# Softmax steps of one head and two key tiles, one visit of maxima per round, one PSUM bank for projections

## The chip, the cores and the metric

The kernel runs on one core of one Trainium2 chip. The time is that of the device for one execution, in microseconds (us); each is the median of some runs. The engines of the core are TensorE (PE in the profile; PEld is its weight load), VectorE (DVE), ScalarE (ACT), GpSimd (POOL) and SyncE (SP, which here only issues DMAs).

## What is computed

A block of attention over 16 images of 512 channels and 1024 positions (cut from the reference):

```python
xn = group_norm(xf, gamma, beta)                                   # 32 groups
qkv = jnp.einsum('oc,bct->bot', w_qkv, xn) + b_qkv[None, :, None]
w = jnp.einsum('bct,bcs->bts', q, k)                               # 8 heads of 64 channels, q and k scaled
w = jax.nn.softmax(w.astype(jnp.float32), axis=-1)
out = jnp.einsum('bts,bcs->bct', w, v)
h = jnp.einsum('oc,bct->bot', w_proj, h) + b_proj[None, :, None]
return (xn + h).reshape(b, c, *spatial)
```

Matrices are float32. The kernel splits each operand into a high and a low float16 part and sums three products (high x high, high x low, low x high).

## The kernel before

A batch image is worked on in four phases (p = 0 to 3), one for each pair of heads; g = 4 b + p numbers them over the batch. A phase has 16 softmax steps s, two in each of 8 rounds r: s = 2r and 2r + 1. Before the change a step takes one half of the queries (512, u = s // 8), one key tile (128) and both heads. All engines run the same rounds, each with its own list, and meet by semaphores.

- **PE** (`phase`, L908): in each half round it computes the scores of a step (`score`, L869: two matmuls a head, K = 128 and K = 65, 512 columns), a maximum visit (`max_pass`, L851), the weighted sum of the step two before (`weigh`, L884: 16 matmuls with the high part of the weights, then 8 with the low part, 64 or 65 columns each), and half a projection tile (`three`, L784: 6 matmuls of 512 columns). A projection tile is a piece of q or k of the phase after next (`qk_project`), of v for the next image (`v_project`) or of the output of the image before (`out_project`); `tile_kind` (L229) says which: rounds 0 to 3 are q and k, rounds 4 to 7 output in p = 0 and 1 and v in p = 2 and 3.
- **Maxima**: the softmax subtracts an upper row maximum, taken from the high parts alone. A visit multiplies, for 128 queries and 512 keys, each of two heads (64 channels each, so partitions 0 to 63 and 64 to 127) into a bank of `side`; DVE reduces both banks (`max_reduce`, L644). Sixteen visits make the maxima of a phase; `max_combine` (L649) joins the halves, PE turns the result (`max_turn`, L864), DVE scales it (`max_finish`, L654) and SP's DMA lays it into a row of `q_main`.
- **ACT**: for each step exp from PSUM into `p32` (`numerators`, L512) and its float16 part `ph` (L519); the high part of each q, k or v tile (`qk_high` L491, `v_high` L496); `read_half` (L525) takes the finished sums of both heads out of `o_acc`, twice a phase, in rounds 0 and 4; in p = 1 also the high part of the normalised image (L530).
- **DVE**: the low part `pl` of twelve steps in sixteen (L668), the low part of tiles (`qk_lower` L620, `v_lower` L626) and the output sum (`add_output` L632), the maxima, and in p = 0 the statistics of the next image.
- **POOL**: `pl` of steps 1, 5, 9, 13 (L372), group norm's affine form and application in p = 1, the division by the row sums (`finish_half`), the residual.

PSUM has eight banks: `sc`, `side`, `proj` and `o_acc` have two each. `p32` has two buffers, so the exp of step s waits for `pl` of step s - 2; `sc` is written anew when its exp is done. With two banks in `proj` a tile may start when the tile two before is read (`bank_free`, L818). PE's order in a round before:

```python
score(b, p, 2 * r, start)
max_pass(g + 1, p + 1, 2 * r + 2)        # in round 7: max_turn(g + 1)
weigh(b, p, 2 * r - 2, vpar)
tile(b, p, r, 0, first, last)
score(b, p, 2 * r + 1, start)
max_pass(g + 1, p + 1, 2 * r + 3)        # in round 7: max_pass(g + 2, p, 0)
weigh(b, p, 2 * r - 1, vpar)
tile(b, p, r, 1, first, last)            # in round 7: and max_pass(g + 2, p, 1)
```

The first and the last image are written out, the 14 between run in a loop of seven turns of two images.

Of the kernel before, what the change touches and what calls it, by code (L numbers as in the profile page):

```python
# [36 lines left out]
def attention_block_kernel(nc, x, gamma, beta, w_qkv_t, b_qkv, w_proj_t, b_proj, out):  # L37
# [11 lines left out]
    with ctx:  # L49
# [47 lines left out]
        max_part = sb("max_part", [P, KT, 2, 2], f32)  # L97
# [34 lines left out]
        acc = o_acc[:, 0, :]  # L132
# [47 lines left out]
        max_combined = sem("max_combined")  # L180
# [29 lines left out]

        def wait_low(engine, g, s):
            mine = sum(t in POOL_STEPS for t in range(s + 1))
            if s in POOL_STEPS:
# [135 lines left out]
        def _(pool):  # L349
# [18 lines left out]
            def low_numerators(g, s):  # L368
                pool.wait_ge(ph_done, g * STEPS + s + 1)
# [58 lines left out]
            def phase(b, p, vpar, first, last):  # L428
# [23 lines left out]
                if p == 2 and last:  # L452
                    for c in range(CT):
# [30 lines left out]
            finish_half(B * PAIRS - 1, 1)  # L484

        @block.scalar
        def _(act):
            def qk_high(g, p, n):
                i, a = n // 2, n % 2
                act.wait_ge(qk_summed, QK * g + n + 1)  # L490
                nc.scalar.activation(nat_h[:, p % 2, i, a * HALF:(a + 1) * HALF], proj[:, n % 2, :], ACT.Identity,  # L491
                                     bias=bq16[:, i * CT + p:i * CT + p + 1]).then_inc(qk_hi, 1)

            def v_high(b, vpar, st):
                act.wait_ge(v_summed, VB * b + st + 1)
                nc.scalar.activation(vh[:, vpar, st, :, 0:D], by_head(proj[:, st % 2, :]), ACT.Copy).then_inc(v_hi, 1)  # L496
# [35 lines left out]
            def phase(b, p, vpar, first, last):  # L532
# [3 lines left out]
                for r in range(KT):  # L536
# [27 lines left out]
            for n in range(2 * QK):  # L564
                qk_high(n // QK, n // QK, n % QK)
            for st in range(KT - 1):
                v_high(0, 0, st)
# [11 lines left out]
            read_half(B * PAIRS - 1, 1)  # L579

        @block.vector
        def _(dve):
# [19 lines left out]
            def gn_center(nb):  # L602
                dve.wait_ge(gmean_summed, nb + 1)
                nc.vector.tensor_copy(gmean[:, :], side[:, 0, 0:CT]).then_inc(gmean_copied, 1)
# [7 lines left out]
            def gn_var(nb):  # L612
                dve.wait_ge(gvar_summed, nb + 1)
                nc.vector.tensor_scalar(var_eps[:, :], side[:, 0, 0:CT], EPS, None, ALU.add).then_inc(var_eps_done, 1)

            def qk_lower(g, p, n):
# [4 lines left out]
                    out=nat_l[:, p % 2, i, half], in0=proj[:, n % 2, :], scalar=bq16[:, i * CT + p:i * CT + p + 1],  # L621
                    in1=nat_h[:, p % 2, i, half], op0=ALU.add, op1=ALU.subtract).then_inc(qk_low, 1)

            def v_lower(b, vpar, st):
                dve.wait_ge(v_hi, VB * b + st + 1)
                nc.vector.tensor_tensor(vl[:, vpar, st, :, :], by_head(proj[:, st % 2, :]), vh[:, vpar, st, :, 0:D],  # L626
                                        ALU.subtract).then_inc(v_low, 1)

            def add_output(bo, a, j):
                dve.wait_ge(out_summed, OB * bo + CT * a + j + 1)  # L630
                dve.wait_ge(resid_done, OB * bo + CT * a + j + 1)
                nc.vector.scalar_tensor_tensor(out=stage[:, j, :], in0=proj[:, j % 2, :], scalar=1.0 / (WS * WS),  # L632
# [16 lines left out]
            def max_combine(g):  # L649
                dve.wait_ge(max_reduced, (g + 1) * STEPS)  # L650
                nc.vector.tensor_tensor(max_all[:, :, :].rearrange("p h n -> p n h"), max_part[:, :, 0, :],
                                        max_part[:, :, 1, :], ALU.max).then_inc(max_combined, 1)

            def max_finish(g, start=False):  # L654
# [3 lines left out]
                nc.vector.tensor_scalar(max_row[:, :], side[0:2 * KT, 1, 0:P], -1.0 / MS, None,  # L658
                                        ALU.mult).then_inc(max_scaled, 1)

            def low_numerators(g, s):
                if s in POOL_STEPS:
# [8 lines left out]
            def invert(g, u):  # L671
                dve.wait_ge(half_read, 2 * g + u + 1)
# [4 lines left out]
            def phase(b, p, vpar, first, last):  # L677
# [5 lines left out]
                for r in range(KT):  # L683
                    if r > 0:
                        low_numerators(g, 2 * r - 1)
                    elif not start:
                        low_numerators(g - 1, STEPS - 1)
                    if r == KT - 1 and has_next:
                        max_finish(g + 1)
                    if r > 0:  # L690
# [3 lines left out]
                    else:  # L694
                        v_lower(b, vpar, KT - 1)
                    if norm and r == KT - 2:
                        dve.wait_ge(stats_done, 2 * CT * (b + 2))
                    if r < KT - 1 and has_next:
                        max_reduce(g + 1, 2 * r + 2)
                    if norm and r == KT - 2:  # L700
                        gn_aggregate(b + 1)
                        gn_center(b + 1)
                    if norm and r == KT - 1:
                        gn_var(b + 1)
# [5 lines left out]
                    if r < KT - 1 and has_next:  # L710
                        max_reduce(g + 1, 2 * r + 3)
                    if r == KT - 1 and has_second:
                        max_reduce(g + 2, 0)
                        max_reduce(g + 2, 1)
# [315 lines left out]
```

## Time and profile before

| | us |
|---|---|
| median of 3 runs | 3567.37 (3566.65 to 3567.57) |
| profiled execution, its own time | 3565.37 |
| its span | 3563.6 |
| PE busy | 3444.5 (97%) |
| DVE busy | 2780.2 (78%) |
| ACT busy | 2503.6 (70%) |
| POOL busy | 1539.6 (43%) |

A line of the profile names the source line, the engine, what is written and read, and its shapes (partitions x elements). Matmuls are pipelined and the ends of matmuls are modelled, so their distance is read from start to start. "x2" joins instructions that follow without a gap. The number in square brackets is the idle time of the engine before the instruction, and the name behind the arrow what ended it.

### The profile page before, as it was taken

Reading aid. Unit: us, or ns where it says so; the run is one execution under the profiler, and the core shown is the slowest. Engines: PE = TensorE matmul, PEld = TensorE weight load, DVE = VectorE, ACT = ScalarE, POOL = GpSimd, SP = SyncE. Lnnn points to the kernel's source line nnn. Section 1 sums busy time; section 2 is a strip of 40 time slices with the busy share of each in tenths; the row PEclk is TensorE's granted clock in tenths of the full one; section 3 lists DMA queues with packets and bytes.
Section 4 is the critical chain, followed back from the end, with each engine's and each line's share of the span. In section 5 each row is a group of like instructions: output and inputs, shape, how many; then the busy total and the mean of one; then the engine's idle time right before and its main releaser. Section 6 shows DMA issues by size and latency. Waiting matters only on the chain.

```text
span 3563.6 us, 93522 instructions
## 1 busy us (share of the span) xinstructions
PE 3444.5 (97%) x37040; PEld 1780.2 (50%) x37040; DVE 2780.2 (78%) x2846; ACT 2503.6 (70%) x2633; POOL 1539.6 (43%) x1026
## 2 busy tenths in 40 slices
PE   5999999999999999999999999999999999999998
PEld 2445555545555455554555455554555545555554
DVE  6877878778787788877787787777877878787775
ACT  2776777767777677776777677676776767767766
POOL 2343536335353443534435254353533526345344
PEclk9999999999999999999999999999999999999999
DMA  2222231232422323213232222223122231241221
GB/s 89 63 52 69 76 84 55 55 83 66 81 62 50 103 53 74 76 34 102 61 69 78 58 76 61 70 75 82 55 58 79 68 82 55 55 97 53 56 78 43
DMA packets 249877, 243.77 MB, mean 68 GB/s; under 512 B 159296, under 2 KB 159296, under 8 KB 249408
## 3 DMA queue, kind: packets, MB, share of 16 engines
q1 hardware_dynamic: 249408, 237.36, 26.5%
q8 instruction: 314, 5.14, 0.6%
q14 instruction: 155, 1.27, 0.1%
HBM read 69.22 MB, written 33.55 MB: 29 GB/s over the span
## 4 chain that ended last, share of the span: by engine, by line
PE 85%; DVE 7%; issue 4%; ACT 3%; POOL 1%; DMA 0%; DVEq 0%; SPq 0%; ACTq 0%; POOLq 0%
PE proj L789 11%; PE proj L790 11%; PE proj L791 11%; PE sc L880 10%; PE sc L881 10%; PE o_acc L895 9%; PE side L860 9%; PE o_acc L903 6%; PE o_acc L897 6%; DVE max_part L646 4%; ACT ph L519 1%; ACT p L512 1%; DVE stats L596 1%; DVE pl L668 1%; POOL pl L372 0%
## 5 line engine op out<-in xcount | busy, mean ns | idle before, releaser
L512 ACT ACTIVATE p<-sc 128x1024 f32<-128x1024 f32 x1024 | 1048.1, 1024 | 816.6 <-PE sc L881 781.3
L372 POOL TENSOR_TENSOR pl<-p,ph 128x1024 f16<-128x1024 f32 x256 | 547.0, 2137 | 1909.4 <-ACT ph L519 1885.6
L646 DVE TENSOR_REDUCE max_part<-side 128x2 f32<-128x1024 f32 x1024 | 1245.5, 1216 | 110.2 <-PE side L860 108.3
L668 DVE TENSOR_TENSOR pl<-p,ph 128x1024 f16<-128x1024 f32 x768 | 1115.9, 1453 | 244.6 <-ACT ph L519 212.3
L519 ACT ACTIVATE ph<-p 128x1024 f16<-128x1024 f32 x1024 | 1081.0, 1056 | 39.4 <-PE o_acc L903 2.8
L880 PE MATMUL sc<-q_cross,k_cross 128*128 128x512 f16 x2048 | 779.8, 381 | 30.0 <-issue 18.4
L881 PE MATMUL sc<-q_main,k_main 65*128 65x512 f16 x2048 | 781.3, 381 | 0.0
L895 PE MATMUL o_acc<-vh,ph 128*128 128x65 f16 x8192 | 640.0, 195 | 0.6 <-ACT ph L519 0.6
L895 PEld LDWEIGHTS o_acc<-vh,ph 128*128 128x128 f16 x8192 | 522.5, 98 | 224.9 <-issue 212.4
L897 PE MATMUL o_acc<-vl,ph 128*128 128x64 f16 x8192 | 632.1, 194 | 0.0
L897 PEld LDWEIGHTS o_acc<-vl,ph 128*128 128x128 f16 x8192 | 532.8, 98 | 2.9
L860 PE MATMUL side<-nat_h 64*128 64x512 f16 x2048 | 400.2, 387 | 33.6 <-DVE max_part L646 32.2
L903 PE MATMUL o_acc<-vh,pl 128*128 128x65 f16 x8192 | 418.1, 193 | 3.3 <-POOL pl L372 2.3
L789 PE MATMUL proj<-xh,wq_h 128*128 128x512 f16 x1024 | 391.4, 382 | 0.0
L790 PE MATMUL proj<-xl,wq_h 128*128 128x512 f16 x1024 | 390.8, 382 | 0.0
L791 PE MATMUL proj<-xh,wq_l 128*128 128x512 f16 x1024 | 390.5, 381 | 0.0
L620 DVE SCALAR_TENSOR_TENSOR nat_l<-proj,bq,nat_h 128x512 f16<-128x512 f32 x256 | 190.9, 746 | 206.4 <-ACT nat_h L491 206.4
L880 PEld LDWEIGHTS sc<-q_cross,k_cross 128*128 128x128 f16 x2048 | 204.3, 100 | 275.1 <-issue 35.8
L860 PEld LDWEIGHTS side<-nat_h 64*128 64x128 f16 x2048 | 97.9, 92 | 478.4 <-issue 367.6
L903 PEld LDWEIGHTS o_acc<-vh,pl 128*128 128x128 f16 x8192 | 319.4, 97 | 3.9 <-POOL pl L372 2.4
L881 PEld LDWEIGHTS sc<-q_main,k_main 65*128 65x128 f16 x2048 | 200.9, 98 | 229.4 <-issue 1.6
L491 ACT ACTIVATE nat_h<-proj,bq 128x512 f16<-128x512 f32 x256 | 175.4, 685 | 83.7 <-PE proj L791 83.7
(83 smaller groups left out, 3400.5 us busy)
## 6 DMA issues: line engine op xcount, KB each, us to landing
x_sb<-x SPq DMA_DIRECT2D x64, 512.0 KB, 6.2
stage<-x SPq DMA_DIRECT2D x120, 256.0 KB, 4.6
y<-stage SPq DMA_DIRECT2D x120, 256.0 KB, 2.0
q_cross<-nat_h SPq DMA_DIRECT2D x128, 128.0 KB, 2.3
q_cross<-nat_l SPq DMA_DIRECT2D x128, 128.0 KB, 2.5
k_cross<-nat_l SPq DMA_DIRECT2D x128, 128.0 KB, 2.4
k_cross<-nat_h SPq DMA_DIRECT2D x128, 128.0 KB, 2.3
q_main<-nat_h SPq DMA_DIRECT2D x128, 128.0 KB, 2.4
```

The lines of the kernel that those rows point to most:

```text
L512: nc.scalar.activation(p32[:, s % 2, :, :], sc[:, :, :], ACT.Exp, scale=1.0 / MS).then_inc(exp_done, 1)
L519: nc.scalar.activation(ph[:, s % RING, :, :], p32[:, s % 2, :, :], ACT.Copy).then_inc(ph_done, 1)
L646: nc.vector.tensor_reduce(max_part[:, m // 2, m % 2, :], side[:, :, :], axis=AX.X, op=ALU.max).then_inc(max_reduced, 1)
L668: nc.vector.tensor_tensor(pl[:, s % RING, :, :], p32[:, s % 2, :, :], ph[:, s % RING, :, :], ALU.subtract).then_inc(pl_done, 1)
L789: mm(bank, wh, mh, start=c == 0, stop=False)
L790: mm(bank, wh, ml, start=False, stop=False)
L860: last = mm(side[:, h, :], nat_h[h * D:(h + 1) * D, p % 2, 0, q0:q0 + P], nat_h[h * D:(h + 1) * D, p % 2, 1, k0:k0 + HALF], start=True, st ...
L880: mm(sc[:, h, :], k_cross[:, par, h, keys], q_cross[:, par, h, queries], start=True, stop=False)
L881: last = mm(sc[:, h, :], k_main[:, par, h, keys], q_main[:, par, h, queries], start=False, stop=True)
L895: mm(o_acc[:, h, n * OW:(n + 1) * OW], ph[:, s % RING, h, queries], vh[:, vpar, st, 2 * p + h, 0:OW], start=st == 0 and n == 0, stop=False ...
L897: mm(o_acc[:, h, n * OW:n * OW + D], ph[:, s % RING, h, queries], vl[:, vpar, st, 2 * p + h, :], start=False, stop=False, skip_group_check ...
L903: last = mm(o_acc[:, h, n * OW:(n + 1) * OW], pl[:, s % RING, h, queries], vh[:, vpar, st, 2 * p + h, 0:OW], start=False, stop=st == KT - ...
```

## The change

A step now takes one head, one half of the queries and two key tiles (`split(s)`: u = s // 8, h = (s // 4) % 2, key tiles 2 (s % 4) and the next). A head's sum is finished after four steps, so `o_acc` needs one bank, and ACT reads it four times a phase, 260 columns each. `side` gets the bank from `o_acc` and one from `proj`: one visit in each round, behind the score of the even step, makes the four products (two key halves, two heads) of a query tile, and one `tensor_reduce` over 2048 columns takes their maxima; `max_combine` goes. `proj` has one bank, so a tile waits for the tile before, and DVE's order puts the low part of the tile first in the round. `max_turn` moves to the end of round 6, the first visit for the phase after next (with its wait for `max_scaled`, which DVE's `max_finish` signals) behind the first score of round 7. The group norm's small matmuls move by half a round to a round. In the prologue and for the last output tiles the projections use the two banks of `sc`. In the last phase DVE does the `pl` that POOL did, and the division; the last image's residual moves from p = 2 to p = 0 and 1.

```diff
-        side = pb("side", [P, 2, HALF], f32)
-        proj = pb("proj", [P, 2, HALF], f32)
-        o_acc = pb("o_acc", [P, 2, HALF], f32)
+        side = pb("side", [P, 2, 2, HALF], f32)
+        proj = pb("proj", [P, HALF], f32)
+        o_acc = pb("o_acc", [P, HALF], f32)
...
+        def on_pool(g, s):
+            return s in POOL_STEPS and not (isinstance(g, int) and g == LAST)
...
+        def split(s):
+            return s // 8, (s // 4) % 2, 2 * (s % 4)
...
-                if p == 2 and last:
-                    for c in range(CT):
+                if p < 2 and last:
+                    for c in (2 * p, 2 * p + 1):
...
-            finish_half(B * PAIRS - 1, 1)
...
-            def read_half(g, u):
-                act.wait_ge(pv_done, g * STEPS + (u + 1) * KT)
+            def read_half(g, u, h):
+                act.wait_ge(pv_done, g * STEPS + 8 * u + 4 * h + 4)
...
-                nc.scalar.activation(att32[:, u, :, :, :].rearrange("t h n w -> t h (n w)"), o_acc[:, :, 0:QB * OW],
+                nc.scalar.activation(att32[:, u, h, :, :].rearrange("t n w -> t (n w)"), o_acc[:, 0:QB * OW],
                                      ACT.Copy).then_inc(half_read, 1)
...
                     if r == 0 and not start:
-                        read_half(g - 1, 1)
-                    if r == KT // 2:
-                        read_half(g, 0)
+                        read_half(g - 1, 1, 1)
+                    if r in (2, 4, 6):
+                        read_half(g, r // 6, (r // 2 - 1) % 2)
...
-            def max_reduce(g, m):
-                dve.wait_ge(max_tile, g * STEPS + m + 1)
-                nc.vector.tensor_reduce(max_part[:, m // 2, m % 2, :], side[:, :, :], axis=AX.X,
+            def max_reduce(g, n):
+                dve.wait_ge(max_tile, g * KT + n + 1)
+                nc.vector.tensor_reduce(max_all[:, :, n], side[:, :, :, :].rearrange("p h k t -> p h (k t)"), axis=AX.X,
                                         op=ALU.max).then_inc(max_reduced, 1)
...
                     if r > 0:
-                        low_numerators(g, 2 * r - 1)
-                    elif not start:
-                        low_numerators(g - 1, STEPS - 1)
-                    if r == KT - 1 and has_next:
-                        max_finish(g + 1)
-                    if r > 0:
                         tile_low(b, p, r - 1, vpar, first, last)
...
+                    if r == KT - 1 and has_next:
+                        max_finish(g + 1, start=False)
+                    if norm and r == KT - 1:
+                        gn_center(b + 1)
+                    if p == 1 and r == 0 and not last:
+                        gn_var(b + 1)
+                    if r > 0:
+                        low_numerators(g, 2 * r - 1)
+                    elif not start:
+                        low_numerators(g - 1, STEPS - 1)
...
-                        max_reduce(g + 1, 2 * r + 2)
+                        max_reduce(g + 1, r + 1)
+                    if r == KT - 1 and has_second:
+                        max_reduce(g + 2, 0)
...
+            def finish_last():
+                tt = nc.vector.tensor_tensor
...
+                tt(high, rows, inv, ALU.mult).then_inc(att_hi, 1)
...
-                elif r < 6:
-                    pe.wait_ge(qk_low, QK * (g + 2) + r - 1)
+                elif r < 5:
+                    pe.wait_ge(qk_low, QK * (g + 2) + r)
                 elif p < 2:
-                    pe.wait_ge(out_ready, OB * (b - 1) + CT * p + r - 5)
+                    pe.wait_ge(out_ready, OB * (b - 1) + CT * p + r - 4)
                 else:
-                    pe.wait_ge(v_low, VB * (b + 1) + key_tile(p, r) - 1)
+                    pe.wait_ge(v_low, VB * (b + 1) + key_tile(p, r))
...
-                for h in range(2):
-                    last = mm(side[:, h, :], nat_h[h * D:(h + 1) * D, p % 2, 0, q0:q0 + P],
-                              nat_h[h * D:(h + 1) * D, p % 2, 1, k0:k0 + HALF], start=True, stop=True)
+                for k in range(2):
+                    for h in range(2):
+                        last = mm(side[:, h, k, :], nat_h[h * D:(h + 1) * D, p % 2, 0, n * P:(n + 1) * P],
+                                  nat_h[h * D:(h + 1) * D, p % 2, 1, k * HALF:(k + 1) * HALF], start=True, stop=True)
                 last.then_inc(max_tile, 1)
...
-                if st == 0 and (u > 0 or not isinstance(g, int) or g > 0):
-                    pe.wait_ge(half_read, 2 * g + u)
+                if st == 0 and (s > 0 or not isinstance(g, int) or g > 0):
+                    pe.wait_ge(half_read, 4 * g + s // 4)
...
                     score(b, p, 2 * r, start)
+                    if p == 1 and r == 0 and not last:
+                        pe.wait_ge(var_eps_done, b + 2)
                     if r < KT - 1 and has_next:
-                        max_pass(g + 1, p + 1, 2 * r + 2)
-                    elif has_next:
-                        max_turn(g + 1)
+                        max_pass(g + 1, p + 1, r + 1)
+                    if norm and r == KT - 1:
+                        pe.wait_ge(gmean_copied, b + 2)
+                    if r == KT - 1 and has_second:
+                        max_pass(g + 2, p, 0)
...
-                    if r < KT - 1 and has_next:
-                        max_pass(g + 1, p + 1, 2 * r + 3)
-                    elif r == KT - 1 and has_second:
-                        max_pass(g + 2, p, 0)
...
-                    if r == KT - 1 and has_second:
-                        max_pass(g + 2, p, 1)
+                    if r == KT - 2 and has_next:
+                        max_turn(g + 1)
+                    if norm and r == KT - 2:
+                        gn_group_mean(b + 1)
+                    if norm and r == KT - 1:
+                        pe.wait_ge(max_reduced, (g + 2) * KT + 1)
+                        gn_group_var(b + 1)
```

## Rows read from the trace of the kernel before

**Rows 1.** The page, part 1: busy time, share of the span and instructions of each engine.

```profile
PE 3444.5 (97%) x37040; PEld 1780.2 (50%) x37040; DVE 2780.2 (78%) x2846; ACT 2503.6 (70%) x2633; POOL 1539.6 (43%) x1026
```

**Rows 2.** The waits of PE, whole span: in total, times, longest (us).

```profile
PE side L860 <- DVE max_part L646: 32.2, 82, 1.3
...
PE sc L880 <- issue: 18.4, 6, 3.4
```

**Rows 3.** The timeline, 2000 to 2004: start, duration (us), engine, line, out<-in [idle before <-releaser].

```profile
1999.75 0.38 PE L791 MATMUL proj<-xh,wq_l 128*128 128x512 f16 x1
1999.87 1.91 DVE L668 TENSOR_TENSOR pl<-p,ph 128x1024 f16<-128x1024 f32 x1
1999.96 0.38 PE L880 MATMUL sc<-q_cross,k_cross 128*128 128x512 f16 x1
...
2000.17 0.69 ACT L491 ACTIVATE nat_h<-proj,bq 128x512 f16<-128x512 f32 x1 [0.33 <-PE proj L791]
...
2000.62 0.38 PE L881 MATMUL sc<-q_main,k_main 65*128 65x512 f16 x1
...
2000.93 0.39 PE L860 MATMUL side<-nat_h 64*128 64x512 f16 x2
...
2001.25 0.20 PE L895 MATMUL o_acc<-vh,ph 128*128 128x65 f16 x1
...
2001.70 0.74 DVE L620 SCALAR_TENSOR_TENSOR nat_l<-proj,bq,nat_h 128x512 f16<-128x512 f32 x1
...
2001.98 0.38 PE L789 MATMUL proj<-xh,wq_h 128*128 128x512 f16 x1
...
2003.28 0.38 PE L880 MATMUL sc<-q_cross,k_cross 128*128 128x512 f16 x1
...
2003.49 1.21 DVE L668 TENSOR_TENSOR pl<-p,ph 128x1024 f16<-128x1024 f32 x1
```

**Rows 4.** The timeline, at the edge between two phases (p = 2 to p = 3).

```profile
1771.05 0.38 PE L881 MATMUL sc<-q_main,k_main 65*128 65x512 f16 x1
...
1771.55 1.02 ACT L512 ACTIVATE p<-sc 128x1024 f32<-128x1024 f32 x1 [0.78 <-PE sc L881]
...
1771.78 0.39 PE L860 MATMUL side<-nat_h 64*128 64x512 f16 x2 [0.34 <-DVE max_part L646]
```

**Rows 5.** The timeline of ACT, first steps of the phase before that edge.

```profile
1717.91 1.02 ACT L512 ACTIVATE p<-sc 128x1024 f32<-128x1024 f32 x1 [1.74 <-PE sc L881]
...
1721.64 1.02 ACT L512 ACTIVATE p<-sc 128x1024 f32<-128x1024 f32 x1 [1.54 <-PE sc L881]
1722.71 0.60 ACT L525 ACTIVATE att<-o_acc 128x520 f32<-128x520 f32 x1
1723.21 1.05 ACT L519 ACTIVATE ph<-p 128x1024 f16<-128x1024 f32 x1
```

**Rows 6.** The timeline of PE, two places of a first phase (p = 0).

```profile
1626.43 0.39 PE L860 MATMUL side<-nat_h 64*128 64x512 f16 x2 [0.32 <-DVE max_part L646]
...
1652.65 0.39 PE L778 MATMUL side<-mv,group_avg 128*128 128x4 f32 x2 [0.47 <-DVE mv L600]
```

**Rows 7.** Groups of instructions by line: count, busy us, mean ns, idle before <-releasers.

```profile
L646 DVE TENSOR_REDUCE max_part<-side 128x2 f32<-128x1024 f32 x1024 | 1245.5, 1216 | 110.2 <-PE side L860 108.3
L668 DVE TENSOR_TENSOR pl<-p,ph 128x1024 f16<-128x1024 f32 x768 | 1115.9, 1453 | 244.6 <-ACT ph L519 212.3 <-issue 19.2 <-PE o_acc L903 4.3
...
L626 DVE TENSOR_TENSOR vl<-proj,vh 128x512 f16<-128x512 f32 x128 | 87.1, 681 | 52.6 <-ACT vh L496 52.6
...
L658 DVE TENSOR_SCALAR max_row<-side 16x128 f16<-16x128 f32 x64 | 17.8, 278 | 88.8 <-PE side L866 88.8
```

**Rows 8.** Busy time by stretch: us, engines (instructions), PEclk (granted clock), DMA share, GB/s.

```profile
1609.20:1611.40 2.20, 2.20 (x7) 0.76 (x5) 2.20 (x4) 0.71 (x1) 0.00 (x0) 0.50 1.02 329
...
3458.56:3502.16 43.60, 35.25 (x478) 19.37 (x478) 34.85 (x32) 33.96 (x34) 28.78 (x14) 0.96 0.32 68
```

**Rows 9.** The timeline of POOL in the last batch's p = 2.

```profile
3475.64 11.32 POOL L455 TENSOR_SCALAR x_sb<-x_sb,bproj 128x1024 f32<-128x1024 f32 x4
```

More of the change, by code:

```diff
@@ L368, in low_numerators @@
             def low_numerators(g, s):
+                if not on_pool(g, s):
+                    return
                 pool.wait_ge(ph_done, g * STEPS + s + 1)
@@ L578, in _ @@
                 phase(B - 1, p, 1, False, True)
-            read_half(B * PAIRS - 1, 1)
+            read_half(LAST, 1, 1)
         @block.vector
@@ L620, in qk_lower, with v_lower @@
                 nc.vector.scalar_tensor_tensor(
-                    out=nat_l[:, p % 2, i, half], in0=proj[:, n % 2, :], scalar=bq16[:, i * CT + p:i * CT + p + 1],
+                    out=nat_l[:, p % 2, i, half], in0=bank[:, :], scalar=bq16[:, i * CT + p:i * CT + p + 1],
                     in1=nat_h[:, p % 2, i, half], op0=ALU.add, op1=ALU.subtract).then_inc(qk_low, 1)
-            def v_lower(b, vpar, st):
+            def v_lower(b, vpar, st, bank=proj):
                 dve.wait_ge(v_hi, VB * b + st + 1)
-                nc.vector.tensor_tensor(vl[:, vpar, st, :, :], by_head(proj[:, st % 2, :]), vh[:, vpar, st, :, 0:D],
+                nc.vector.tensor_tensor(vl[:, vpar, st, :, :], by_head(bank[:, :]), vh[:, vpar, st, :, 0:D],
                                         ALU.subtract).then_inc(v_low, 1)
@@ L719, in phase @@
                             gn_stats(b + 1, n)
+            def finish_last():
+                tt = nc.vector.tensor_tensor
+                rows = att32[:, 1, :, :, 0:D]
+                inv = inv_sum[:, 1, :, :].unsqueeze(3).to_broadcast([P, 2, QB, D])
+                high = att_qh[:, 1, :, :, :].rearrange("t n h d -> t h n d")
+                low = att_ql[:, 1, :, :, :].rearrange("t n h d -> t h n d")
+                dve.wait_ge(att_lo, 2 * LAST + 1)
+                dve.wait_ge(att_turned[1], TURNED * LAST)
+                dve.wait_ge(inv_done, 2 * LAST + 2)
+                tt(high, rows, inv, ALU.mult).then_inc(att_hi, 1)
+                dve.wait_ge(att_hi, 2 * LAST + 2)
+                tt(rows, rows, inv, ALU.mult).then_inc(att_scaled, 1)
+                dve.wait_ge(att_scaled, 2 * LAST + 2)
+                tt(low, rows, high, ALU.subtract).then_inc(att_lo, 1)
             for n in range(2 * CT):
@@ L792, in three, with qk_project @@
                 return last
-            def qk_project(g, p, n, part):
+            def qk_project(g, p, n, part, bank=proj):
                 i, a = n // 2, n % 2
@@ L797, in qk_project @@
                 half = slice(a * HALF, (a + 1) * HALF)
-                last = three(proj[:, n % 2, :], lambda c: (wq_h[:, c, cols], wq_l[:, c, cols]),
+                last = three(bank[:, :], lambda c: (wq_h[:, c, cols], wq_l[:, c, cols]),
                              lambda c: (xh[:, c, half], xl[:, c, half]), part)
@@ L801, in qk_project, with v_project @@
                     last.then_inc(qk_summed, 1)
-            def v_project(st, part):
+            def v_project(st, part, bank=proj):
                 pos = slice(st * P, (st + 1) * P)
-                last = three(proj[:, st % 2, :], lambda c: (xh[:, c, pos], xl[:, c, pos]),
+                last = three(bank[:, :], lambda c: (xh[:, c, pos], xl[:, c, pos]),
                              lambda c: (wq_h[:, c, 2 * C:3 * C], wq_l[:, c, 2 * C:3 * C]), part)
@@ L808, in v_project, with out_project @@
                     last.then_inc(v_summed, 1)
-            def out_project(a, j, part):
+            def out_project(a, j, part, bank=proj):
                 cols = slice(j * P, (j + 1) * P)
                 half = slice(a * HALF, (a + 1) * HALF)
-                last = three(proj[:, j % 2, :], lambda c: (wp_h[:, c, cols], wp_l[:, c, cols]),
+                last = three(bank[:, :], lambda c: (wp_h[:, c, cols], wp_l[:, c, cols]),
                              lambda c: (ah[:, c, half], al[:, c, half]), part)
@@ L956, in _ @@
                 for part in range(2):
-                    last = three(acc[:, j:j + 1], lambda c: (wp_h[:, c, cols], wp_l[:, c, cols]),
+                    last = three(o_acc[:, j:j + 1], lambda c: (wp_h[:, c, cols], wp_l[:, c, cols]),
                                  lambda c: (bv_h[:, c:c + 1], bv_l[:, c:c + 1]), part)
@@ L969, in _ @@
                             pe.wait_ge(v_low, k - 1 - 2 * QK)
+                    bank = sc[:, k % 2, :] if k < 2 * KT - 1 else proj
                     if k < 2 * QK:
[L971 removed]
+                        qk_project(k // QK, k // QK, k % QK, part, bank)
                     else:
[L973 to L975 removed]
+                        v_project(k - 2 * QK, part, bank)
+                    if 6 <= k < 14 and part == 1:
+                        max_pass(0, 0, k - 6)
                     if k == 14 and part == 1:
                         max_turn(0)
[L978 to L979 removed]
+                    if k == 15 and part == 1:
+                        max_pass(1, 1, 0)
+            pe.wait_ge(v_low, KT - 1)
             pe.wait_ge(bproj_ready, 1)
```

154 lines of the change are left out of this document (61 added, 93 removed).

## The prediction

> **What bounds the kernel now.** I read the engine shares first [rows 1]: PE is busy 97% of the span, DVE 78%, ACT 70%. PE's matmuls are drawn with modelled ends, so the share alone proves little; the waits of PE [rows 2] say more. DVE's maxima hold it up for 32.2 us in all, and the turns of the loop for 18.4 us, up to 3.4 us each, which the change doesn't touch. Then I read PE's own pace, from start to start [rows 3]. Half a round takes 2003.28 - 1999.96 = 3.32 us, and nothing in it is a wait for another engine: score 2000.62 - 1999.96 + 0.22 = 0.87; the maximum visit from there to 2001.25 = 0.41; weigh 0.73 (24 matmuls, to 2001.98); six projection matmuls 1.30, so 0.216 for 512 columns. A phase is 16 halves, 53.1 us, and measures 1771.55 - 1717.91 = 53.6 [rows 4, 5]. So PE's issue bounds the kernel, and the only things worth money are what PE issues and where it stands still.
>
> **What a visit costs.** Two matmuls of 512 columns, one on partitions 0-63 and one on 64-127, start together (x2 at 2000.93). The last score matmul starts at 2000.62; another of its kind would start 0.22 later, the visit starts 0.31 later: 0.09 for changing into the half-height array. From the visit's start to weigh's first matmul are 0.32, where 512 columns take 0.216 elsewhere: 0.10 for changing back. So 0.41 buys 0.216 of streaming.
>
> **Part 1, one visit per round.** Before: two visits in a round, 0.82 us. After: four matmuls in one visit. The unknown price is the second pair. No visit of before has one. Nearest rows: 0.216, if it streams right behind the first (as all 512-column matmuls of one kind do), or 0.32, if it waits as weigh does after a visit; it can't be below the 0.216 in which its half of the array is still streaming. I take 0.216, since both pairs use the array in the same way, so 0.63 per round and 0.195 saved. PE-bound rounds: 9 in the prologue, 60 phases of 8, and 16 in the last batch = 505; 505 x 0.195 = 98.5 us. With 0.32 it would be 0.09 x 505 = 46.
> The Trainium skill (TensorEngine Tiling (Array Packing), Key Properties) says that changing the tiling mode, "not just tile", drains TensorE. The two steps of 0.09 and 0.10 agree. By the same words a second pair in the same mode has no drain, which gives the first of the two sums; no row of before has such a pair.
>
> **Part 2, stalls that go.** At each phase's edge two visits follow one another, with one score between, and the second waits for DVE: L881 at 1771.05, visit at 1771.78, 0.73 where 0.31 is the rule, so 0.42, released by DVE's reduce [rows 4]. With one visit a round that pair is gone: 61 x 0.42 = 25.5. In the first phase of a batch DVE's statistics delay a reduce (visit at 1626.43, 0.32 idle; the drawn end of a matmul lies 0.16 behind the next free slot, less the 0.09 of the mode: 0.39), and the group mean waits for the aggregate at the end (0.47 + 0.16 = 0.63) [rows 6]. Both get the slack of half a round or more: 15 x 1.02 = 15. Sum 40.8.
>
> **Part 3, the stall that comes.** PE now makes the visit for the phase after next right behind score(14), where it must wait for max_scaled, and DVE puts tile_low(6) ahead of max_finish. Let 0 be the start of score(14); PE wants the visit at 0.97.
> In phases p = 2 and 3 tile 6 is a v tile, whose low part waits for ACT. The round is 6.44 long (below), max_turn adds 0.11 before score(14). The last matmul of score(13) starts at -2.36; exp 0.42 later (the lag of nat_h behind its last matmul, 1999.75 to 2000.17 [rows 3]) at -1.94; the new read_half 1.07 later at -0.87; a 520-wide one of 0.60 lets the next start after 0.50 [rows 5], so drawn ends overlap by 0.10; 260 wide, at exp's 1.02 for 1024 columns, it takes 0.38 and holds ACT 0.28: ph at -0.59; v_high 0.95 later (ph's 1.05 less 0.10) at 0.36; v_lower at 1.0; max_finish 0.60 later, 0.28 long [rows 7]: 1.88, PE goes on at 1.93. That is 0.96 per edge, 30 edges: 29 us. In p = 0 and 1 tile 6 is an output tile without ACT: DVE 0.1 to 0.7, max_finish to 1.0, the copy of the group mean to 1.1 in p = 0: 0.05 to 0.15 each, taken in the allowance below. I find no cover for the 0.96: PE has nothing else in its queue.
>
> **Part 4, one bank for projections.** Tile r may start when tile r - 1 is read by ACT and DVE; before, there was a whole round of slack. Round after, by the prices above: score 0 to 0.87, visit 0.97 to 1.50, weigh to 2.24, tile to 3.53, score to 4.41, weigh to 5.14, tile to 6.44. The last tile matmul before the round lies at -0.22; ACT may start at 0.20. ACT itself: exp of the odd step at 4.61, ph at 5.68, nat_h at 6.62 = 0.20 of the next round, or 0.48 where a read_half stands between. nat_l 0.70 later, at 1.2 in the worse case, 0.74 long [rows 3], and PE may go at 2.0, wanted at 2.24. An output tile is read by 0.9, a v tile with the read by 1.9. So the bank is free in time, with 0.24 to 1.3 us to spare, if DVE is free at 1.2.
> DVE per round: nat_l 0.66, two pl at 1.13 alone (1.21 at 2003.49 less 0.08, by which 1999.87 + 1.91 overlaps nat_l at 2001.70 [rows 3]), the reduce. A 2048-wide reduce isn't in the trace: 512 columns take 0.68 and 1024 take 1.216 [rows 7], so 2048 take 1.216 + 2 x 0.535 = 2.29 (bounds: 2.43, two old ones, and 2.2). Sum 5.1 of 6.44. A pl beside a busy POOL takes 1.9 (1999.87 [rows 3]; all have a mean of 1.453 [rows 7]); with two such 6.6, which ends 1.2 into the next round: just in time. POOL takes one pl in every odd round. In p = 0 three statistics (512 wide, so about 0.6 each) come in odd rounds: up to 6.6 as well. I allow 0.27 us a phase for what collides, p = 0 and 1 with their edges more than the others: 60 x 0.27 = 16 us (bounds 0 and 60 x 1.0, where each long DVE queue costs the 0.24 to 0.7 by which a slow pl makes it late).
>
> **Parts at no cost.** Steps of one head and two key tiles: the same 4 score and 24 weigh matmuls of the same shapes, so PE pays nothing. ACT reads o_acc four times a phase, 4 x 0.29 against 2 x 0.50 = +0.16 us a phase, hidden: ACT needs 2 x 2.1 + 0.7 + 0.15 of 6.44. The read follows the last weigh of a head, and the next head's weigh comes 3 us later. score(2r + 2) waits for exp(2r + 1), which ends at 5.63, wanted at 6.44; 0.8 of slack without the visit that covered it. max_combine goes (0.2, off the path). If ACT lost this slack, each round would pay its lateness.
>
> **Part 5, last batch and start.** In the last batch's p = 2 PE is busy 35.25 of 43.6 us [rows 8]; POOL's four residual operations of 11.32 us [rows 9] hold its pl back and everything behind it. They move to p = 0 and 1, two each, 5.7 us, where POOL has 12.9 us (two rounds) between two of its pl and its other work in p = 0 and 1 is short of that. What is next is ACT, 33.96 busy, and the edge: 37.5, so 6 gained. The last p = 3 has neither tiles nor visits and is bound by ACT, 2.1 a step; it stays. In the prologue max_finish comes one tile later, and the first scores wait for its DMA: +1. The finish on DVE lies beside output projections: 0.
>
> **Sum.** Profiled execution 3565.37 (span 3563.6): -98.5 - 40.8 - 6 + 29 + 16 + 1 = -99.3, so 3466. The median of the runs is 2.0 above the profiled one: 3468.
>
> **Rivals.** (a) The second pair waits for a drain, 0.32 instead of 0.216: +52, 3520. For it: no row shows a pair behind a pair. Against: matmuls of one kind follow at 0.216 everywhere.
> (b) The single bank becomes the bound: DVE or ACT delivers tile r - 1 late in nearly every round. From 0.2 us a round on (505 x 0.2 = 101) the gain is gone; at 0.25, 126, the time is 3594, slower than before. For it: two slow pl and a nat_l fill DVE to 6.6 of 6.44. Against: most pl are 1.2 long, and odd rounds have only one on DVE. A milder form, 0.1 a round, gives 3518.
> (c) The allowance and the edge stalls are too high, because DVE has pauses before to catch up in: without the 16 and half of the 29, 3437.
> (d) The new waits at the edge bring PE to half clock. At a turn of the loop PE waits up to 3.4 us [rows 2], and after one, at 1609.2 to 1611.4, the granted clock was 0.50, half of 2.4 GHz [rows 8]; six projection matmuls at twice 0.216 are 1.3 us lost. The edges' waits of 0.42 are not followed by it. 29 edges x 1.3 = 38: 3506. The Trainium skill (TensorE: Matmul & The Clock Gate, A second HAM failure mode: psum-queue depth-cycling) describes a kernel that lost its clock by short idle times while it cycled through banks; it would speak for this rival, and the trace so far doesn't agree, since 0.42 us at every edge left phases at 53.6.
> That the change makes fewer visits than it says is excluded by the code; only their price is open, and that is (a).
>
> **Chances.** Forecast 0.62 (3445 to 3492), (a) 0.13, (b) mild 0.08 and full 0.06, (c) 0.08, (d) 0.03. The range leaves out full (b) and half of (c): 3437 to 3530. 0.2% is 7 us, about what this kernel's timing can tell from no change. Faster 0.90, same 0.03, slower 0.07.
>
> **What the profile after would show.** In a visit, the second pair 0.22 behind the first, and weigh 0.32 behind the second (else (a)). A wait of PE's visit for max_row of 0.9 to 1.0 behind score(14) in p = 2 and 3 and nearly none in p = 0 and 1. No wait at the first projection matmul of a round (else (b), named with nat_l or vl). A reduce of 2.29 us. Phases of 51.6 us plus the edge. I am wrong if a half without a visit isn't 2.90 us: then PE isn't paced by its own issue there.

## The result and the profile after

The changed kernel takes 3435.27 us (median of 4 runs, 3430.96 to 3440.79) against 3567.01 before: ratio 0.963, 95% interval 0.962 to 0.965. The forecast was 3468 with a range from 3437 to 3530: the median lies 2 us below the lower end, 132 us gained where 99 were summed. Timed again (five runs) it took 3438.59, and the nine runs together have a median of 3437.8, just inside the range and still 30 us below the forecast. So the sign and most of the mechanism came out and the size did not.

The profiled execution took 3440.79 (before 3565.37). Its page, parts 1 and 5 (L654 is the reduce, L871 the visit), stands beside [rows 1, 7]:

```profile
PE 3328.4 (97%) x37040; PEld 1780.8 (52%) x37040; DVE 2631.3 (77%) x2277; ACT 2452.9 (71%) x2761; POOL 1525.2 (44%) x1019
...
L654 DVE TENSOR_REDUCE max_all<-side 128x2 f32<-128x2048 f32 x512 | 1169.5, 2284 | 67.1 <-PE side L871 66.9
```

PE issues the same 37040 matmuls in 125 us less, and the wider reduce takes 2.28 us where 2.29 were forecast. PE's waits, as [rows 2]:

```profile
PE side L871 <- DVE max_row L661: 27.3, 31, 0.9
...
PE sc L892 <- issue: 14.6, 6, 2.6
...
PE proj L800 <- DVE vl L634: 0.2, 1, 0.2
```

The reduce's 32.2 us are replaced by 27.3 for max_row, 31 times. Waits for the single projection bank sum to 0.2.

The timeline of one visit after, as [rows 3]: last score matmul, the visit (x4), weigh's first matmul, the tile's first matmul, and DVE's low part of the tile before.

```profile
1665.16 0.38 PE L893 MATMUL sc<-q_main,k_main 65*128 65x512 f16 x1
...
1665.47 0.60 PE L871 MATMUL side<-nat_h 64*128 64x512 f16 x4
...
1665.62 0.75 DVE L628 SCALAR_TENSOR_TENSOR nat_l<-proj,bq,nat_h 128x512 f16<-128x512 f32 x1 [1.89 <-ACT nat_h L499]
...
1666.01 0.20 PE L908 MATMUL o_acc<-vh,ph 128*128 128x65 f16 x1
...
1666.75 0.38 PE L800 MATMUL proj<-xh,wq_h 128*128 128x512 f16 x1
```

Into the visit 0.31, from its start to weigh 0.54. Over the 502 visits between a score and a weigh the medians are 0.312 into it, 0.226 from the first pair to the second, and 0.308 from there to weigh. nat_l ended at 1666.37 and PE wanted the bank at 1666.75: 0.38 to spare.

The edge in p = 2, as [rows 4]: the last matmul of score(14), tile 6's low part (which waits for ACT's vh), max_row and the visit.

```profile
1703.83 0.38 PE L893 MATMUL sc<-q_main,k_main 65*128 65x512 f16 x1
1704.09 0.69 DVE L634 TENSOR_TENSOR vl<-proj,vh 128x512 f16<-128x512 f32 x1 [1.13 <-ACT vh L504]
...
1704.70 0.27 DVE L661 TENSOR_SCALAR max_row<-side 16x128 f16<-16x128 f32 x1
...
1705.11 0.61 PE L871 MATMUL side<-nat_h 64*128 64x512 f16 x4 [0.90 <-DVE max_row L661]
```

1705.11 - 1703.83 = 1.28 where 0.31 is the rule: 0.97. The same place in p = 1, where tile 6 is an output tile:

```profile
809.47 0.38 PE L893 MATMUL sc<-q_main,k_main 65*128 65x512 f16 x1
...
809.52 0.27 DVE L661 TENSOR_SCALAR max_row<-side 16x128 f16<-16x128 f32 x1
...
809.93 0.61 PE L871 MATMUL side<-nat_h 64*128 64x512 f16 x4
```

That is 0.46, so PE loses 0.15 here, and 0.18 in p = 0 (0.49), though no wait is listed for either.

From the first exp of each phase, the time by stretch (us, worked out; the 14 images of the loop summed):

| | before | after | difference |
|---|---|---|---|
| up to the first exp | 92.3 | 91.7 | -0.7 |
| first image | 208.2 | 200.4 | -7.7 |
| 14 images, p = 0 | 777.6 | 735.8 | -41.8 |
| p = 1 | 751.3 | 722.1 | -29.2 |
| p = 2 | 751.0 | 734.9 | -16.1 |
| p = 3 (with the loop's turns) | 771.2 | 751.2 | -20.0 |
| last image | 185.3 | 175.9 | -9.4 |
| behind the last exp | 26.8 | 26.8 | 0.0 |

### The profile page after: what moved, and what is told of

It reads as the page before. It is cut to its first block, busy times and chain, and to the rows that moved or that the text cites. A ratio compares the mean times of both kernels' runs of the same rounds, so it can differ in the third digit from the quotient of the medians.

```text
span 3438.9 us, 93392 instructions
## 1 busy us (share of the span) xinstructions
PE 3328.4 (97%) x37040; PEld 1780.8 (52%) x37040; DVE 2631.3 (77%) x2277; ACT 2452.9 (71%) x2761; POOL 1525.2 (44%) x1019
## 3 DMA queue, kind: packets, MB, share of 16 engines
q1 hardware_dynamic: 249408, 237.36, 27.3%
## 4 chain that ended last, share of the span: by engine, by line
PE 93%; issue 2%; ACT 2%; DVE 2%; POOL 0%; DMA 0%; SPq 0%; DVEq 0%; ACTq 0%; POOLq 0%
PE sc L892 12%; PE sc L893 12%; PE proj L800 12%; PE proj L802 12%; PE proj L801 12%; PE o_acc L908 8%; PE side L871 8%; PE o_acc L916 7%; PE o_acc L910 7%; ACT ph L527 1%; ACT p L520 1%; PE sc L800 1%; PE sc L801 1%; PE sc L802 1%; ACT vh L504 1%
## 5 line engine op out<-in xcount | busy, mean ns | idle before, releaser
L381 POOL TENSOR_TENSOR pl<-p,ph 128x1024 f16<-128x1024 f32 x252 | 539.1, 2139 | 1607.1 <-ACT ph L527 1603.9
L654 DVE TENSOR_REDUCE max_all<-side 128x2 f32<-128x2048 f32 x512 | 1169.5, 2284 | 67.1 <-PE side L871 66.9
L671 DVE TENSOR_TENSOR pl<-p,ph 128x1024 f16<-128x1024 f32 x772 | 1025.8, 1329 | 22.8 <-ACT ph L527 22.8
L908 PEld LDWEIGHTS o_acc<-vh,ph 128*128 128x128 f16 x8192 | 544.6, 98 | 278.1 <-issue 213.0
L802 PE MATMUL proj<-xh,wq_l 128*128 128x512 f16 x992 | 376.5, 380 | 0.0
L801 PE MATMUL proj<-xl,wq_h 128*128 128x512 f16 x992 | 376.3, 379 | 0.0
L800 PE MATMUL proj<-xh,wq_h 128*128 128x512 f16 x992 | 376.3, 379 | 0.0
L871 PE MATMUL side<-nat_h 64*128 64x512 f16 x2048 | 311.9, 383 | 31.0 <-DVE max_row L661 27.3
L431 POOL TENSOR_TENSOR att_qh<-att,inv_sum 128x512 f16<-128x512 f32 x127 | 231.3, 1821 | 161.5 <-DVE inv_sum L678 161.5
L634 DVE TENSOR_TENSOR vl<-proj,vh 128x512 f16<-128x512 f32 x121 | 83.7, 692 | 219.3 <-ACT vh L504 219.3
```

The costliest lines, as they stand in the source:

```text
L654: nc.vector.tensor_reduce(max_all[:, :, n], side[:, :, :, :].rearrange("p h k t -> p h (k t)"), axis=AX.X, op=ALU.max).then_inc(max_reduce ...
L671: nc.vector.tensor_tensor(pl[:, s % RING, :, :], p32[:, s % 2, :, :], ph[:, s % RING, :, :], ALU.subtract).then_inc(pl_done, 1)
L800: mm(bank, wh, mh, start=c == 0, stop=False)
L801: mm(bank, wh, ml, start=False, stop=False)
L802: last = mm(bank, wl, mh, start=False, stop=c == CT - 1)
L908: mm(o_acc[:, n * OW:(n + 1) * OW], ph[:, s % RING, k, queries], vh[:, vpar, st + k, head, 0:OW], start=st + k == 0 and n == 0, stop=False ...
```

## The experiments

There are twelve runs: the changed kernel again, and eleven edited kernels. Ratios are against the kernel before on the same chip; differences in us are against the changed kernel (3435 to 3439) unless the text says otherwise.

**Again.** The changed kernel as it is.

> The changed kernel as it is, timed again. The four times so far lie between 3431 and 3441, and the one with the highest mean clock (0.999) is the shortest, the one with the lowest (0.996) the longest. Theory: the spread is the half-clock stretches after the loop's turns, so the times follow the mean granted clock, about 3.4 us for 0.001, and the median stays at 3435 +- 4. Rival: the spread has another source, and the times don't order by clock.

Measured 3438.59. The nine times by their clock: 0.999: 3430.96; 0.998: 3434.55, 3437.76; 0.997: 3435.99, 3436.99, 3439.84; 0.996: 3438.59, 3440.79, 3441.59. The order holds roughly, with overlaps. The second kernel without a loop (below) says more: its five runs lie within 1.0 us, all at 0.999.

**Two visits.** The same banks, matmuls and reduce, with the second pair behind weigh.

```diff
-                        max_pass(g + 1, p + 1, r + 1)
+                        max_pass(g + 1, p + 1, r + 1, (0,))
...
                         weigh(b, p, 2 * r - 2, vpar)
...
+                    if r < KT - 1 and has_next:
+                        max_pass(g + 1, p + 1, r + 1, (1,))
...
```

> The changed kernel with its four maximum matmuls of a round made in two visits again, one before and one behind the first weigh, with the same banks and the same single reduce. Theory (the gain is the change of array mode, 0.203 us for each visit saved): 505 x 0.203 = +102 us, so 3537, and rounds of 6.63 us. Rival (the gain comes from DVE's single reduce, the removed half-round waits or the step's new shape): under +30, so under 3465.

Measured 3563.99 (ratio 0.999, 0.998 to 1.000): +125, nearly the whole gain. The even steps of a round are 0.21 longer (3.74 against 3.53 from exp to exp in p = 1), so 505 x 0.21 = 106 is the price of the visits. The rest stands at the edge of p = 1: its step 14 takes 4.68 instead of 3.59, 1.1 x 14 = 15. There the visit now waits for max_row too (45 such waits in the span instead of 31); that the later reduce pushes pl and with it max_finish is read from DVE's order and not tested. The rival falls.

**Finish first.** DVE's max_finish ahead of tile 6's low part.

```diff
+                    if r == KT - 1 and has_next:
+                        max_finish(g + 1, start=False)
                     if r > 0:
                         tile_low(b, p, r - 1, vpar, first, last)
...
-                    if r == KT - 1 and has_next:
-                        max_finish(g + 1, start=False)
```

> The changed kernel with DVE's max_finish ahead of the low part of tile 6 in round 7. Theory: the 0.97 us for which PE waits behind score(14) in p = 2 and 3 is only that order, so -0.97 x 30 = -29, so 3406, with phases p = 2 and 3 of 51.5 us in place of 52.4 and 52.5. Rival: another wait comes in its place (the one bank for the tile, the statistics in p = 0), and less than 10 us is gained, 3425 or more.

Measured 3411.25 (0.957, 0.955 to 0.958), -27. Phases p = 2 and 3 take 51.5; the 0.97 is gone, and so is the 0.15 of p = 1 (51.43 instead of 51.58). In p = 0 the copy of the group mean, still behind the tile, now ends last, and the phase is 0.2 us longer than in the changed kernel:

```profile
PE side L871 <- DVE gmean L612: 4.4, 14, 0.3
```

**pl first.** The odd step's pl ahead of the tile's low part, the order of before.

```diff
+                    if r > 0:
+                        low_numerators(g, 2 * r - 1)
...
                     if r > 0:
                         tile_low(b, p, r - 1, vpar, first, last)
...
-                    if r > 0:
-                        low_numerators(g, 2 * r - 1)
```

> The changed kernel with DVE's pl of the odd step ahead of the low part of the tile, as the kernel before had it. Theory (the one bank has 0.2 to 0.5 us of slack, as laid out by hand): in even rounds an undisturbed pl (1.13) lets the tile's low part end at 2.25, wanted at 2.24, so no cost; one slowed beside POOL (about one in six) costs 0.75: about 30 us; and in p = 1 the variance of the norm comes 1.35 late, 20 us. Sum +50 (25 to 110): 3485. Rival (the bank has ample slack and the order is worth nothing): under +10. Rival (the bank is short even now): over +110.

Measured 3533.88 (0.991, 0.989 to 0.992): +95, in the range but twice the middle. The expected term for p = 1 is there, the waits for the tile were undersized:

```profile
PE proj L800 <- DVE stage L640: 20.4, 28, 0.8
PE side L871 <- DVE var_eps L622: 17.9, 15, 1.3
...
PE proj L800 <- DVE nat_l L628: 16.9, 63, 0.5
```

DVE's own pl stand in the even rounds, four in each phase. Of these 16 places in an image, 9 have a pl slowed beside POOL (1.38 to 2.14 us instead of 1.2), where one in six was assumed. So the single bank lives on DVE's order. Without it three quarters of the gain are lost.

**Step's shape alone**, on the kernel before: `split`, four reads of o_acc, one bank of it; maxima and projections unchanged.

> The kernel before with the new shape of the softmax step alone (one head, two key tiles, one bank of o_acc read four times a phase); maxima, projection banks and orders are as before. Theory: PE issues the same matmuls and ACT hides two more reads, so 0 +- 4 us, and phases of 53.6 us. Rival: the step's shape carries a part of the gain that I put down to the visits, -20 us or more; or four waits for o_acc instead of two cost PE over 0.2 us each, +25 or more.

Measured 3571.32 against 3568.36 (1.0007, 0.9998 to 1.0016): no difference that can be told. The profiled execution has one all the same in the last image: its p = 2, where POOL has the residual, takes 47.4 instead of 43.6.

**A delay in front of the tile's low part**, first as an addition of two SBUF operands.

```diff
+                    if 0 < r < KT - 1:
+                        wait_high(b, p, r - 1, first, last)
+                        dve.wait_ge(idled, (KT - 2) * g + r)
+                        nc.vector.tensor_tensor(idle_out[:, :], idle_in[:, :], idle_in[:, :], ALU.add).then_inc(idled, 1)
```

> The changed kernel with an addition of 256 columns on DVE (about 0.33 us) between the wait for the tile's high part and the tile's low part, in rounds 1 to 6. It is extra work with no use. Theory (slack of the one bank, laid out by hand: 0.24 us where a q or k tile follows a read_half, 0.41 for v after a read, 0.53 for q and k else, over 1 for an output tile): 0.33 - 0.24 = 0.09 in two rounds of each phase, +11 us, so 3450. Rival (no slack, each round pays): 0.33 x 6 x 60 = +119. Rival (more slack than laid out): 0.

> The same with 512 columns (about 0.60 us). Theory: 0.36 in two rounds, 0.07 in two and 0.19 in one of a v phase, +57 us, so 3496. Rival (no slack): 0.60 x 6 x 60 = +216. Rival (more slack than laid out, 0.6 or more): under +10.

Measured 3712.24 and 3831.91 (1.040 and 1.073), +274 and +394: against every theory above, since even "no slack" said 119. The timeline says why (POOL's pl, the addition, nat_l, and PE's tile):

```profile
1624.66 2.13 POOL L384 TENSOR_TENSOR pl<-p,ph 128x1024 f16<-128x1024 f32 x1 [11.88 <-ACT ph L530]
...
1625.21 1.86 DVE L704 TENSOR_TENSOR idle_out<-idle_in 128x256 f32<-128x256 f32 x1 [1.65 <-ACT nat_h L502]
...
1627.00 0.74 DVE L633 SCALAR_TENSOR_TENSOR nat_l<-proj,bq,nat_h 128x512 f16<-128x512 f32 x1
...
1627.79 0.39 PE L818 MATMUL proj<-xh,wq_h 128*128 128x512 f16 x1 [1.40 <-DVE nat_l L633]
```

The addition needs 0.41 alone; here it ended at 1627.07, 0.28 behind the end of POOL's operation (1626.79). In odd rounds POOL's pl begins just before it, and PE waited 1.4 us. The nat_l behind it took its usual 0.74. In the larger one the clock adds to it: PE ran 98 us at a granted clock of 0.50 there, 27 us in the changed kernel.

**The same delay as a copy out of PSUM.**

```diff
-                        nc.vector.tensor_tensor(idle_out[:, :], idle_in[:, :], idle_in[:, :], ALU.add).then_inc(idled, 1)
+                        nc.vector.tensor_copy(idle_out[:, :], proj[:, 0:256]).then_inc(idled, 1)
```

> The changed kernel with a copy of 256 columns from the projection bank (about 0.33 us on DVE) between the wait for the tile's high part and the tile's low part, in rounds 1 to 6. It is extra work with no use. The earlier delay was an addition of two SBUF operands, and it took 0.41 us alone but 1.86 beside a POOL operation, ending 0.28 behind POOL's; the tile's low part, which reads PSUM and one SBUF operand, never took longer than 0.75. Theory (the bank's slack is 0.32 us in the tightest rounds and 0.19 in two rounds of p = 2, as the trace of the changed kernel shows; only additions of two SBUF operands wait for POOL): +5 us, so 3443. Rival (any further DVE operation at this place costs as much as the addition did, since PE has no slack): +274 as measured for it, or at least 0.33 x 6 x 60 = +119.

> The same with 512 columns (about 0.60 us). Theory: 0.28 us over the slack in rounds 1 and 3 (0.41 in p = 2), about 0.1 in rounds 2 and 4 and 0.14 in one round of p = 2 and 3, +56 us, so 3494. Rival (no slack): +216 or more.

Measured 3458.21 and 3540.14, +20 and +102 (0.970 and 0.992). The row of the first over the span, and that of the addition:

```profile
L702 DVE COPY idle_out<-proj 128x256 f32<-128x256 f32 x384 | 162.7, 424 | 446.9 <-ACT nat_h L501 337.7 <-ACT vh L506 83.4 <-PE proj L818 21.9
```

```profile
L704 DVE TENSOR_TENSOR idle_out<-idle_in 128x256 f32<-128x256 f32 x384 | 421.8, 1099 | 469.9 <-ACT nat_h L502 363.5 <-ACT vh L507 81.9 <-PE proj L820 20.9
```

The same place and width: mean 424 ns, at most 0.43 us, where the addition had 1099. The rival's least price, 119, isn't paid by the small one, so the slack exists. From exp to exp rounds 1 and 3 pay 0.13, in p = 2 0.26, round 4 of p = 0 pays 0.19, and the others nothing. The large one pays 0.39 in rounds 1 and 3 (0.53 in p = 2), 0.2 to 0.3 in 2 and 4, 0.2 in round 5 of p = 2 and 3, and 1.3 at the edge of p = 1. In rounds 1 and 3 both pay about 0.1 more than was expected, and the copies are that much longer: 0.42 and 0.69 us where 0.33 and 0.60 were assumed. With these, slacks of 0.32 and 0.19 give 0.10 and 0.23 for the small one and 0.37 and 0.50 for the large one. So the slack was right and the length of the delay wrong; the 0.19 in p = 0 and the edge of p = 1 were not laid out.

**The last image's residual on POOL in p = 2 again.**

> The changed kernel with the last image's four residual operations on POOL again in p = 2. Theory: they hold POOL's pl there, and the last p = 2 takes 43.6 us as before in place of 38.9, everything else the same: +5. Rival: what shortened that phase is DVE's shorter list of maxima, and it stays under 40.

Measured 3446.99 (a single run). The last p = 2 takes 45.4 instead of 38.9, and all phases of the other images are the same within 0.8 us in sum for each p. The rival falls, though the theory's 43.6 is passed as well. The step's new shape makes the same operations dearer (47.4 in split_alone), so moving them is worth 6.5 to 7.5 us in this kernel (the phase takes 37.9 in the changed kernel's second profile).

**The loop written out**, twice, with max_finish ahead of the tile's low part: once with all of the norm's small operations ahead of it too, once with the copy of the mean alone (`gn_copy`).

```diff
-            with pe.Fori(0, (B - 2) // 2) as i:
+            for i in range((B - 2) // 2):
...
+                    if norm and r == KT - 1:
+                        gn_copy(b + 1)
```

> The changed kernel with max_finish and the norm's small operations ahead of the low part of the tile, and with the loop of seven turns written out. Against the changed kernel (3436 to 3439): -27 as measured for the order, -3 for the norm's 0.2 us wait in p = 0, and for the loop: six turns of 2.8 us (phase p = 3 before a turn against the others) and the half-clock stretches behind them of 1.3 us, -25. Sum 3384, with no half-clock stretch between the first and the last image. Rival: the pauses come from fetching instructions and not from the turn, and the longer program has them too: 3405 or more.

Measured 3395.23 (0.952, 0.950 to 0.953), 11 above. No turn costs anything any more (every p = 3 of the 14 images takes 51.43 or 51.44), and no half-clock stretch lies between the first and the last image, so the longer program has no such pauses and the rival falls. What stands against that is round 7 of p = 0:

```profile
1371.73 2.13 POOL L381 TENSOR_TENSOR pl<-p,ph 128x1024 f16<-128x1024 f32 x1 [5.03 <-ACT ph L527]
...
1371.91 1.96 DVE L614 TENSOR_TENSOR dev<-mv,gmean 128x4 f32<-128x4 f32 x1
...
1374.93 0.39 PE L800 MATMUL proj<-ah,wp_h 128*128 128x512 f16 x1 [1.06 <-DVE stage L640]
```

An operation on 4 columns of two SBUF operands lasted 1.96 us and ended at 1373.87; POOL's had ended at 1373.86. The tile's low part stood behind it.

> The changed kernel with the loop written out, max_finish and the copy of the group mean ahead of the low part of the tile, and the rest of the norm's operations behind it again. In the first unrolled kernel one of these (dev, two SBUF operands, 1.55 us beside POOL against 0.16) stood ahead of the tile's low part, and PE waited 1.1 us for the tile before in round 7 of p = 0. Theory: 0.86 x 14 = -12 and the copy's wait -3 from 3395, so 3380 +- 3. Rival: the wait has another source: 3392 or more.

Measured 3378.32 (3377.95 to 3378.94; 0.947, 0.946 to 0.948), as expected. This kernel is 57 us faster than the changed one and 188 faster than the one before.

## Why the prediction came out as it did

**What bounds it: right.** PE's issue does: a half round without a visit takes 2.89 us where 2.90 was the forecast. Phase p = 1 went from 53.66 to 51.58, which is eight visits at 0.21 and 0.4 for the edge, 0.55 gained less 0.15 that the new order costs.

**The price of a visit: right, slightly low.** 0.82 - 0.31 - 0.54 + 0.22 (the score's own slot) gives 0.19 to 0.20, the medians give 0.20, and a whole round of p = 1 went from 6.625 to 6.414, 0.21. The difference is in weigh: behind a visit its 24 matmuls take 0.73, behind a score 0.72. With 0.21 where 0.195 was used the sum gains 8 us. Two visits put back 106 of it. The second pair costs 0.23, rival (a) is out.

**Stalls that go: right.** p = 0 lost 3.06 a phase: 1.69 for the visits and 1.37 for the rest. Of that, the 0.98 by which p = 0 came closer to p = 1 stands for the 1.02 of the statistics and the group mean.

**The stall that comes: right to a hundredth.** 0.96 laid out by hand, 0.97 measured, 30 times; the waits list 27.3 us, since a matmul's drawn end hides a part, and finish_first gained 27 net.

**One bank: the slack was right, the allowance wrong.** This is the step that failed, a term of the sum that was mis-sized. The layout gave 0.24 us where a tile follows a read_half and 0.53 elsewhere, counted after 0.05 of hand-over. The trace has, from the end of nat_l to the tile, medians of 0.37 and 0.51 (0.23 and 0.57 in p = 2), so 0.32 and 0.46 after the hand-over: within 0.1. Yet I added 0.27 us a phase, 16 us, mostly "for what collides", on the ground that pl takes 1.9 beside POOL. About 5 us of it were spent, at the edges of p = 0 and 1 (0.18 and 0.15, about 15 times each), for which the prediction had 0.05 to 0.15. Nothing was spent on collisions: PE waited 0.2 us for the bank in all, and p = 1 without its 0.15 takes 51.43, which is eight rounds of 6.414 and 0.1 for max_turn. The runs show why. What POOL delays on DVE is the operation with two SBUF operands (pl, the added addition, dev). The low part of a tile reads PSUM and one SBUF operand; none of the 256 nat_l took more than 0.75. It stands first in the round, and of the 772 pl behind it, 197 of them over 1.3 us, PE waited for a single one, 0.6 us. I had the 1.9 in the trace and charged it to the path without asking which of DVE's operations it could hit. The same oversight made pl_first too cheap by half and sank the delays.

**The rest.** Of the 25 us between the sum (3466) and the profiled execution (3440.8), about 11 are the allowance for collisions, 8 the visits, 3 the edges of p = 0 and 1 (0.55 gained in p = 1 where 0.42 was summed), and 3 the six turns of the loop, which I had held constant. A p = 3 before a turn stands 21.2 us in all above the common length before the change and 17.3 after, while the p = 0 behind the turns cost 1.0 more. The first image gained 7.7 where its share of the sum was 5.9; its p = 0 gained the most (51.3 to 46.5), and why is open. The last image gained 9.4, as in the sum, but not in the same places: 0.3 more in each of p = 0 and 1, 4.7 instead of 6 in p = 2, and 0.7 in p = 3, where nothing was summed. The other 5.5 of the distance to the median of four is chance: the profiled execution was the longest of its four, while I had carried over the 2 us by which the median of before lay on the other side. Without that, the time would have been inside the range and the terms as wrong as they are. That the turns of a loop scatter the times is supported by the kernel without one: 1.0 us from lowest to highest against 10.6 over nine runs of the changed kernel.

**Rivals.** (b) did not happen, but pl_first shows it was one reordering away. (d) did not happen: the phases with 0.97 of waiting kept their length, and the half-clock stretches lie at the loop's turns and in the first and last image. It is not excluded for longer waits: in delay_large, where PE waits up to 2.2 us for nat_l, such stretches lie in the middle of phases as well. Of (c), the larger part of the allowance was true; the other half, that the edges cost less, was not.

## What to carry to other kernels

Where PE paces a kernel, count the visits in another array mode, not only matmuls: here 0.21 us for each, and merging two visits is worth it even if it takes a bank away from work that then depends on another engine's order. With one bank in place of two, put its reader first in its engine's round and lay the round out by hand: that layout was good to 0.1 us. Don't add a lump for collisions; ask of each operation on the path whether it is of the kind that the trace shows to be slowed.

## What the runs showed of the hardware

- A DVE operation with two SBUF operands that begins while a POOL operation runs ends just behind it, whatever its own size: 256 columns took 1.86 us instead of 0.41, and 4 columns 1.96 instead of 0.16. In delay_small 288 of the 384 additions began beside a running POOL operation, and 286 of them ended 0.28 to 0.33 us behind its end; the other two, beside the residual's tensor_scalar, took 0.43, and why is open. The 96 that began with POOL idle took 0.41 to 0.43, also where POOL began during them. Copies out of PSUM in the same place (at most 0.43 in 384), reductions out of PSUM (2.28 to 2.29 in 512) and the nat_l, with one PSUM and one SBUF tensor (0.74 to 0.75 in 256), kept their time. The Trainium skill (VectorE: DVE Perf Modes, Two Vector instructions with no wait between them) says in passing that the second SBUF read interface is shared with GpSimd, and that two SBUF tensor inputs use it; these rows fit that.
- A visit in the half-height array (K = 64, two matmuls side by side) costs 0.21 us beyond its streaming: 0.09 going in, 0.10 coming out and 0.01 in the weigh behind it. Changes between score, weigh and projection, all in the full array or 65 rows of it, cost nothing that can be read (0.218 from the last score matmul to weigh, 0.216 between two of one kind). A second pair in the same mode came 0.226 behind the first.
- A turn of the program's loop held PE for up to 2.6 us and was in four of six cases followed by a stretch at a granted clock of 0.50, which is 1.2 GHz. With the loop written out both were gone: finish_first and unrolled_2 differ by 33 us, 5 of them the wait for the group mean, so the six turns and their stretches were worth some 28; the times then agreed within 1.0 us.
